# Attention column factors: from a scaling of the rows on POOL to a scaling on DVE behind the transposes

### What does this kernel compute?

```python
scores = jnp.einsum('bhlfc,bhmgc->bhlfmg', q, k) / jnp.sqrt(jnp.float32(c))
a = jax.nn.softmax(scores, axis=4)   # over m, 64 long
a = jax.nn.softmax(a, axis=5)        # over g, 16 long
z = jnp.einsum('bhlfmg,bhmgc->bhlfc', a, v)
```

### What was edited?

The tile is no longer multiplied by the column factors before the transposes. The transposes wait for the second exponential only, and PE transposes the 128 x 64 factors ("flip"), right behind the scores; ACT copies the flipped 64 x 128 factors twice, into the lower and the upper half of the partitions of `c_t`, between the first four and the last four far exponentials. DVE multiplies each transposed half from PSUM by `c_t` into `a_t`, in place of ACT's copy. The column sums begin with a tree on POOL (1024 to 512 to 256 elements) and DVE reduces 256 to 64. One more far sum goes from DVE to ACT's accumulator. In PE's list the preparation and "ask" now come behind the product with the tokens, which itself runs one step later, and directly ahead of the transposes. The flip is a third fill of `ps_t` in each step.

```diff
-    DVE_SUMS = 10
+    DVE_SUMS = 9
...
+        half_sum, part_sum = sb("a_half_sum", [P, T // 2]), sb("a_part_sum", [P, 2, T // 4])
+        col_sum, col_inv, c_t = sb("a_col_sum", [P, 2, L]), sb("a_col_inv", [P, 2, L]), sb("a_c_t", [P, 2, P])
...
-            return (n - 14) // UNIT if n % UNIT == 2 and 14 <= n and (n - 14) // UNIT < UNITS else None
+            return (n - 15) // UNIT if n % UNIT == 3 and 15 <= n and (n - 15) // UNIT < UNITS else None
 
         def ends(n):
 
-            u = (n - 16) // UNIT
-            return u if n % UNIT == 0 and n >= 16 and u % H == H - 1 and u < UNITS else None
+            u = (n - 17) // UNIT
+            return u if n % UNIT == 1 and n >= 17 and u % H == H - 1 and u < UNITS else None
...
             for n in range(END + 1):
+                if 0 <= n - 5 < N:
+                    add("flip", n - 5)
...
             def place(i):
-                if i >= 2:
-                    pe.wait_ge(emptied, i - 1)
+                if i >= 2 and kinds[i - 2][0] == "turn":
+                    pe.wait_ge(scaled2, nth[kinds[i - 2]])
+                elif i >= 2:
+                    pe.wait_ge(emptied, nth[kinds[i - 2]])
                 return ps_t[:, i % 2, :]
...
+            def flip(t):
+                out = place(fill["flip", t])
+                pe.wait_ge(col_inverted, t + 1)
+                transpose(nc, out[0:L, 0:P], col_inv[:, t % 2, :], k["ident"][:]).then_inc(filled, 1)
+
             def turn(t):
-                pe.wait_ge(scaled2, t + 1)
+                pe.wait_ge(exp2, t + 1)
...
                 if n < N:
                     score(n)
+                if 0 <= n - 5 < N:
+                    flip(n - 5)
+                if 11 <= n and (n - 11) // UNIT < UNITS:
+                    weigh((n - 11) // UNIT, (n - 11) % UNIT)
+                if joins(n) is not None:
+                    join(joins(n))
                 b, at = prepared(n)
                 if b is not None:
                     prepare(b, at)
                 if asked(n) is not None:
                     ask(asked(n))
-                if 10 <= n and (n - 10) // UNIT < UNITS:
-                    weigh((n - 10) // UNIT, (n - 10) % UNIT)
-                if joins(n) is not None:
-                    join(joins(n))
...
-            def turn_copy(t):
-                u, j = t // UNIT, t % UNIT
-                for half in range(2):
-                    i = fill["turn", t, half]
-                    act.wait_ge(filled, i + 1)
-                    if j == 0 and half == 0 and u >= 2:
-                        act.wait_ge(weighted, u - 1)
-                    nc.scalar.activation(a_t[:, u % 2, 4 * half:4 * half + 4, j * P:(j + 1) * P], ps_t[:, i % 2, :].rearrange("p (i q) -> p i q", q=P),
-                                         ACT.Copy).then_inc(emptied, 1)
+            def flip_copy(t):
+                i = fill["flip", t]
+                act.wait_ge(filled, i + 1)
+                if t >= 2:
+                    act.wait_ge(scaled2, 2 * (t - 1))
+                nc.scalar.activation(c_t[0:L, t % 2, :], ps_t[0:L, i % 2, 0:P], ACT.Copy)
+                nc.scalar.activation(c_t[L:P, t % 2, :], ps_t[0:L, i % 2, 0:P], ACT.Copy).then_inc(emptied, 1)
...
-            def far(t):
+            def far(t, groups):
...
-                for g in range(NEAR, F):
+                for g in groups:
...
-                if 0 <= n - 7 < N:
-                    turn_copy(n - 7)
                 if joins(n) is not None:
                     u_copy(joins(n))
                 if 0 <= n - 3 < N:
                     second(n - 3)
                 if 0 <= n - 1 < N:
-                    far(n - 1)
+                    far(n - 1, range(NEAR, NEAR + 4))
+                if 0 <= n - 5 < N:
+                    flip_copy(n - 5)
+                if 0 <= n - 1 < N:
+                    far(n - 1, range(NEAR + 4, F))
...
-            def columns(t):
-                pool.wait_ge(col_inverted, t + 1)
-                view = s[:, t % RING].rearrange("p (g m) -> p g m", g=F)
-                pool.tensor_tensor(view, view, col_inv[:, t % 2, None, :].to_broadcast([P, F, L]), ALU.mult).then_inc(scaled2, 1)
+            def tree(t):
+                pool.wait_ge(exp2, t + 1)
+                if t >= 1:
+                    pool.wait_ge(quartered, t)
+                pool.tensor_tensor(half_sum[:], s[:, t % RING, 0:T // 2], s[:, t % RING, T // 2:T], ALU.add).then_inc(halved, 1)
+                pool.wait_ge(halved, t + 1)
+                if t >= 2:
+                    pool.wait_ge(col_summed, t - 1)
+                pool.tensor_tensor(part_sum[:, t % 2], half_sum[:, 0:T // 4], half_sum[:, T // 4:T // 2], ALU.add).then_inc(quartered, 1)
...
+                if 0 <= n - 4 < N:
+                    tree(n - 4)
                 if 0 <= n - 2 < N:
                     rows(n - 2)
-                if 0 <= n - 5 < N:
-                    columns(n - 5)
...
             def column_sums(t):
-                dve.wait_ge(exp2, t + 1)
-                nc.vector.tensor_reduce(col_sum[:, t % 2], s[:, t % RING].rearrange("p (g m) -> p m g", g=F), AX.X, ALU.add).then_inc(col_summed, 1)
+                dve.wait_ge(quartered, t + 1)
+                nc.vector.tensor_reduce(col_sum[:, t % 2], part_sum[:, t % 2].rearrange("p (g m) -> p m g", m=L), AX.X, ALU.add).then_inc(col_summed, 1)
 
             def column_inverse(t):
                 dve.wait_ge(col_summed, t + 1)
                 if t >= 2:
-                    dve.wait_ge(scaled2, t - 1)
-                nc.vector.reciprocal(col_inv[:, t % 2], col_sum[:, t % 2]).then_inc(col_inverted, 1)
+                    dve.wait_ge(filled, fill["flip", t - 2] + 1)
+                nc.vector.reciprocal(col_inv[:, t % 2, :], col_sum[:, t % 2]).then_inc(col_inverted, 1)
+
+            def scale(t, half):
+                u, j = t // UNIT, t % UNIT
+                i = fill["turn", t, half]
+                dve.wait_ge(filled, i + 1)
+                if half == 0:
+                    dve.wait_ge(emptied, nth["flip", t])
+                if j == 0 and half == 0 and u >= 2:
+                    dve.wait_ge(weighted, u - 1)
+                nc.vector.tensor_tensor(a_t[:, u % 2, 4 * half:4 * half + 4, j * P:(j + 1) * P], ps_t[:, i % 2, :].rearrange("p (i q) -> p i q", q=P),
+                                        c_t[:, t % 2, None, :].to_broadcast([P, 4, P]), ALU.mult).then_inc(scaled2, 1)
...
                 if 0 <= n - 1 < N:
                     top(n - 1)
+                if 0 <= n - 7 < N:
+                    scale(n - 7, 0)
                 if 0 <= n - 2 < N:
                     row_sums(n - 2)
-                if 0 <= n - 5 < N:
-                    column_inverse(n - 5)
+                if 0 <= n - 7 < N:
+                    scale(n - 7, 1)
                 if 0 <= n - 2 < N:
                     row_inverse(n - 2)
+                if 0 <= n - 4 < N:
+                    column_sums(n - 4)
                 if 0 <= n - 1 < N:
                     shift(n - 1)
                 if 0 <= n - 4 < N:
-                    column_sums(n - 4)
+                    column_inverse(n - 4)
 
 
 def two_by_two(eng, count, step, depth, unroll=2):
```

More of the change, by code:

```diff
@@ L181, in attention @@
     PER_B = 2 * H * UNIT
-    END = N + 16
+    END = N + 17
     with ExitStack() as ctx:
@@ L193, in attention @@
         row_sum, row_inv = sb("a_row_sum", [P, 2, F]), sb("a_row_inv", [P, 2, F])
-        col_sum, col_inv = sb("a_col_sum", [P, 2, L]), sb("a_col_inv", [P, 2, L])
+        half_sum, part_sum = sb("a_half_sum", [P, T // 2]), sb("a_part_sum", [P, 2, T // 4])
+        col_sum, col_inv, c_t = sb("a_col_sum", [P, 2, L]), sb("a_col_inv", [P, 2, L]), sb("a_c_t", [P, 2, P])
         ps_s, ps_t = ps("a_ps_s", [P, 2, T]), ps("a_ps_t", [P, 2, 512])
@@ L200, in attention @@
         row_summed, row_inverted, scaled1, exp2 = sem("row_summed"), sem("row_inverted"), sem("scaled1"), sem("exp2")
-        col_summed, col_inverted, scaled2 = sem("col_summed"), sem("col_inverted"), sem("scaled2")
+        halved, quartered, col_summed = sem("halved"), sem("quartered"), sem("col_summed")
+        col_inverted, scaled2 = sem("col_inverted"), sem("scaled2")
         weighted, u_copied, joined, z_copied, based, added = sem("weighted"), sem("u_copied"), sem("joined"), sem("z_copied"), sem("based"), sem("added")
@@ L248, in attention @@
         fill = order_of_fills()
+        by_act, by_dve = [w for w in fill if w[0] != "turn"], [w for w in fill if w[0] == "turn"]
+        nth = {w: i + 1 for part in (by_act, by_dve) for i, w in enumerate(part)}
+        kinds = list(fill)
         @block.sync
@@ L274, in prepare @@
                 else:
-                    pe.wait_ge(emptied, fill["prepare", b, 1] + 1)
+                    pe.wait_ge(emptied, nth["prepare", b, 1])
                     for i in range(TILES):
@@ L282, in ask @@
                 out = place(fill["ask", u])
-                pe.wait_ge(emptied, fill["prepare", b, 3] + 1)
```

(18 more changed lines are left out.)

### What does the profiler show before the change?

How to read it: one execution, slowest core, us unless ns; L and a number is a source line. 1 busy time by engine, 2 the same in 40 slices (tenths; PEclk the granted TensorE clock), 3 DMA queues, 4 the chain that set the end, 5 groups by cost and what they waited for, 6 DMA issues and landing times. The chain is left out here.

```text
span 3825.9 us, 57306 instructions
## 1 busy us (share of the span) xinstructions
PE 3606.1 (94%) x14908; PEld 2095.1 (55%) x14908; DVE 3156.4 (83%) x4851; ACT 3321.9 (87%) x11394; POOL 2898.8 (76%) x2186
## 2 busy tenths in 40 slices
PE   7999999999999999999999999998877999999877
PEld 4555555555555555555555555554445777777556
DVE  6999999999999999999999999995336777776531
ACT  6999999999999999999999999996765777777531
POOL 4888888888888888888888888885653888888600
PEclk9999999999999999999999999999986999999768
DMA  1000000000000000000001000000001121112317
GB/s 45 1 1 1 12 1 1 12 1 1 12 1 1 1 12 1 1 12 1 1 1 29 1 1 1 1 1 1 1 3 42 56 58 56 58 56 59 108 66 250
DMA packets 73676, 92.27 MB, mean 24 GB/s; under 512 B 9868, under 2 KB 37587, under 8 KB 73363
## 3 DMA queue, kind: packets, MB, share of 16 engines
q1 hardware_dynamic: 72050, 87.40, 7.6%
q10 hardware_dynamic: 1312, 1.31, 0.1%
HBM read 79.78 MB, written 4.72 MB: 22 GB/s over the span
## 5 line engine op out<-in xcount | busy, mean ns | idle before, releaser
L409 ACT ACTIVATE a_s<-a_ps_s,a_minus_top 128x64 f32<-128x64 f32 x4096 | 1289.4, 653 | 5.5 <-DVE a_minus_top L495 5.4
L461 POOL TENSOR_TENSOR a_s<-a_s,a_row_inv 128x1024 f32<-128x1024 f32 x512 | 974.7, 1904 | 398.6 <-DVE a_row_inv L530 397.1
L466 POOL TENSOR_TENSOR a_s<-a_s,a_col_inv 128x1024 f32<-128x1024 f32 x512 | 1213.2, 2370 | 0.0
L409 ACT ACTIVATION_READ_ACCUMULATOR a_s<-a_ps_s,a_minus_top 128x1 f32 x3072 | 1030.2, 554 | 0.0
L295 PE MATMUL a_ps_s<-a_x_k,a_q_t 128*128 128x512 f32 x2048 | 992.2, 607 | 37.6 <-ACT a_s L409 10.0
L512 DVE TENSOR_REDUCE a_col_sum<-a_s 128x64 f32<-128x1024 f32 x512 | 994.3, 1942 | 0.0
L306 PE MATMUL a_ps_u<-a_a_t,x_tok 128*128 128x512 f32 x2048 | 962.3, 592 | 2.8 <-ACT a_u_t L386 2.8
L379 ACT ACTIVATE a_a_t<-a_ps_t 128x512 f32<-128x512 f32 x1024 | 722.8, 914 | 18.4 <-PE a_ps_t L36 18.3
L421 ACT ACTIVATE a_s<-a_s 128x1024 f32<-128x1024 f32 x512 | 700.5, 1368 | 0.4 <-POOL a_s L461 0.4
L36 PEld LDWEIGHTS a_ps_t<-ident,a_s 128*128 128x128 f32 x4096 | 475.4, 141 | 320.2 <-issue 260.9
L306 PEld LDWEIGHTS a_ps_u<-a_a_t,x_tok 128*128 128x128 f32 x2048 | 386.8, 190 | 480.0 <-issue 475.9
(11 more groups left out here) (240 smaller groups left out, 4588.3 us busy)
## 6 DMA issues: line engine op xcount, KB each, us to landing
m_reach<-sums SPq DMA_DIRECT2D x128, 256.0 KB, 3.2
ring_w<-in_L_ffn_weight SPq DMA_DIRECT2D x128, 256.0 KB, 7.9
x_in<-in_x SPq DMA_DIRECT2D x8, 512.0 KB, 4.4
x_tok<-in_x SPq DMA_DIRECT2D x16, 256.0 KB, 5.7
m_c_t<-m_bc_t SPq DMA_DIRECT2D x32, 128.0 KB, 2.3
out<-e_out SPq DMA_DIRECT2D x16, 256.0 KB, 2.3
y<-e_y_quad ACTq DMA_DIRECT2D x64, 4.0 KB
s_w_qkv<-in_L_conv_wk ACTq DMA_DIRECT2D x1, 512.0 KB, 4.8
```

The costliest lines, as they stand in the source:

```text
L409: last = nc.scalar.activation(s[:, t % RING, g * L:(g + 1) * L], ps_s[:, t % 2, g * L:(g + 1) * L], ACT.Exp, bias=minus_top[:, t % 2, g:g ...
L461: pool.tensor_tensor(view, view, row_inv[:, t % 2, :, None].to_broadcast([P, F, L]), ALU.mult).then_inc(scaled1, 1)
L466: pool.tensor_tensor(view, view, col_inv[:, t % 2, None, :].to_broadcast([P, F, L]), ALU.mult).then_inc(scaled2, 1)
```

### How long did it take before?

| what | value |
|---|---|
| time, median of 3 | 3828.15 us (3826.84 to 3836.11) |
| profiled execution: its own time / its span | 3827.67 us / 3825.9 us |
| busy over the span: PE, ACT, DVE, POOL | 94%, 87%, 83%, 76% |
| busy from 700 to 1300 us (600 us): PE, ACT, DVE, POOL | 588.1, 596.8, 577.3, 509.5 us |
| granted TensorE clock, 700 to 1300 us | 1.00 |
| POOL, rows times inverse row sums, mean of one | 1904 ns |
| POOL, tile times column factors, mean of one | 2370 ns |
| DVE, column sums (1024 in), mean of one | 1942 ns |
| DVE, inverse of 64 column sums, mean of one | 543 ns |
| DVE, shift (512 from PSUM), mean of one | 653 ns |
| POOL, addition of two 128x512, mean of one | 1273 ns |

### Faster or slower?

Change in run time: +0.26%.

The kernel after the change takes 3842.69 us (median of 7 runs, 3838.43 to 3845.29) against 3831.98 us for the kernel before (median of 7 runs, 3826.84 to 3839.11): the ratio is 1.0026, with a 95% interval of 1.0014 to 1.0037. It is slower by 5 to 14 us, and 10.7 us by the medians. The forecast was 3839 us.

A forecast was written before the change was run, and what follows sets the result against it. The prediction took PE alone to bound the changed kernel, with ACT, DVE and POOL at or below 4.6 us a tile. Terms of -70, -12, +56, +33 and +4 us summed to +11 us, giving 3839 us, range 3785 to 3885 us.

The forecast's parts named there:

- waiting in plain steps: Attention, PE ahead of the score passes: the wait for the far exponentials, 75 us in all, should nearly vanish, -70 us.
- waiting in steps with the query projection: PE, second half of the transposes: 127 waits of about 0.4 us for ACT's copy, 51 us against 18 us, +33 us.
- waiting in steps with the turn of a result: Attention, PE: the wait for the end's copy should shrink, -12 us.
- waiting in steps that prepare a batch: PE in the batch preparations: they behave like the query projection ahead of the transposes, +4 us.
- the passes that transpose the factors: PE's path: 512 flips at 0.109 us each, an eighth of the transposes' 0.87 us, +56 us.
- ACT bounded before, and its relief pays: Attention: ACT hardly idles, PE waits 75 us for it; 0.95 us of copies a tile go, about 0.5 and 0.1 come.
- From then on PE alone bounds: Attention after the change: ACT, DVE and POOL at or below 4.6 us a tile, PE about 4.8 us with batch work.
- The projection directly ahead of the transposes makes them wait: PE's list: ACT's copy takes about 0.85 us to the release, the first half covers only 0.43 us; +33 us.
- The forecast's rival, a gain down to about 3785 us,: ACT's ready results keep PE fed, the projection's wait stays small, others go: about 3785 us; faster by over 0.3% had 0.35.

### Why was the prediction right in its sum?

The main cause of the measured outcome: the change took the waiting for ACT out of PE's plain steps, those with only one tile's own passes (75 us), and PE, which is the bound from then on, got slightly more back to do and to wait for: 56 us for transposing the column factors ("flips", 512 passes of 0.11 us) and 37 us of waiting behind the query projection, which now stands directly ahead of the transposes. The forecast of 3839 us named both sides of this sum, and the chip gave 3842.7 us against 3832.0 us, 1.0026 times the kernel before (1.0014 to 1.0037). That is a small rest of large terms: the forecast gave a loss of over 0.3% the highest chance (0.42) and a change within 0.3% either way, as it came, the lowest (0.23).

The sum can be read from PE's steps, as the distance between the score passes of neighbouring tiles less what PE's passes take, scaled to all 512 tiles:

| term | forecast | from the steps, us |
|---|---|---|
| waiting in plain steps | -70 | 348 x 0.215 = 75 before, 0 after: -75 |
| waiting in steps with the query projection | +33 | 113 x 0.235 = 27 before, 113 x 0.567 = 64 after: +37 |
| waiting in steps with the turn of a result | -12 | 16 x 1.36 = 22 before, 16 x 0.53 = 8 after: -13 |
| waiting in steps that prepare a batch | +4 | 7 x 1.8 = 12 before, 7 x 2.6 = 18 after: +6 |
| the passes that transpose the factors | +56 | 512 x 0.11: +56 |
| sum | +11 | +11 (measured +10.7) |

The numbers in front are those of steps of each kind among the 512. The five steps that prepare a batch take 30.2 us together before and 30.7 us after, for 28.4 and 28.1 us of passes, seven times; they hold 14 of the 127 projections. In part the agreement is luck: for the projection the forecast put 51 us after (127 waits of 0.4 us) and 18 us before, where the steps show 64 and 27 us for 113 of them, and the two errors of 13 and 9 us mostly cancel.

Point by point:

- **ACT bounded before, and its relief pays.** Right. With the second exponential of the kernel before done on half of its columns, which took 0.43 us of ACT a tile off, the time fell from 3832.7 to 3744.9 us; with a quarter of the column sums off DVE it stayed (ratio 0.9995, 0.9986 to 1.0005). The relief in the change itself is smaller, by the starts 0.95 us of copies less 0.57 us for two copies of 64 x 128 and 0.09 us for one more sum, 0.29 us a tile; the forecast had about 0.35. After the change the plain step stands at 4.42 us, exactly PE's passes; that the relief of ACT alone did this, and not also the product's later place and the earlier start of the transposes, is likely but no run shows it.
- **From then on PE alone bounds.** Right. One more flip for each tile made the kernel 54 us slower, and leaving the flips out (ACT copies a constant in their place) made it 51 us faster, for 512 x 0.11 = 56 us of passes.
- **The projection directly ahead of the transposes makes them wait.** Right in the mechanism; the term was under-sized. The forecast had about 0.4 us for each wait: 0.85 us from the projection's last pass to the release of its buffer, less 0.43 us that the first half of the transposes covers. The steps show 0.57 us: the release took 0.94 us (ACT's copy starts 0.20 us after the first half of the transposes and takes 0.69 us, and the second half follows 0.05 us later), and the transposes behind the wait need 0.07 us more than in an unbroken row. With the projection between the halves of the product with the tokens, nothing else moved, the kernel took 3782.6 us instead of 3842.7 us and 0.9878 times (0.9861 to 0.9894) the kernel before. So it is this one place in PE's list that turns a gain of about 48 us into a loss of 11 us.
- **The forecast's rival, a gain down to about 3785 us,** asked that the wait at the projection stay small and the others go. The small wait didn't come by itself, but the kernel with the projection moved gives this time within 3 us.
- **Where the reading went on beyond the forecast:** the gains of the two repairs don't add. Without the flips and with the projection moved the time was 3765.2 us, 78 us less and not 111: ACT then reaches its copy of the projection too late for PE (0.32 us of waiting in such a step). The copies that stood in for those of the flips cost ACT 0.08 us a tile more than these, so part of the missing 33 us may be the run's own.

A page of the Trainium skill, "Perfetto Trace Analysis", in its section "Identifying the Most-Contended Engine", says that for VectorE, ScalarE and GpSimd the busy share fairly measures how close they are to their limit, but that TensorE's matmul busy share does not. This case agrees on both counts: ACT's 596.8 us of 600 named the bound of the kernel before, while PE showed 588.1 us when it waited in its plain steps and 587.6 us when it did so no more. Its waits and the starts of its passes told the two apart.

The same skill's page "TensorE: Matmul & The Clock Gate", in the part "PE-mode transpose", gives about 275 ns for a 128 x 128 transpose inside a kernel (its figure in isolation is for bf16; the tiles here are f32). The records here agree, with 273 ns in the median, but that is a length in the record: the next pass goes out 109 ns later, and about that is what a flip costs (54 us for 512 more of them is 105 ns each).

### What carries over to other kernels?

When an engine is relieved, price what the change puts on the engine that comes next, and by the distance between starts, not by the lengths of the records: here 512 passes of 0.11 us and one stall in every fourth tile ate the 0.22 us of waiting that three tiles of four held in the mean. A producer that fills one of two shared buffers should have other work of the same engine behind it, long enough for the copy that empties the buffer; here 0.86 us of independent passes in between were worth 60 us. And a repair is worth its full price only until the next engine is full: two repairs of 60 and 51 us gave 78 together, though part of the rest may be the slower copies of that run.

### What did the runs show of the hardware?

The length of an ACT instruction in the record was longer where ACT never idled. The far exponentials have the same form before and after, 128 x 64 from PSUM, and follow each other at the same distance of 0.29 us with the read of the sum (1505.18, 1505.46, 1505.76 us before; 1530.53, 1530.82, 1531.11 us after). Yet their mean length was 653 ns before and is 321 ns after, by these groups of the kernel after (second columns: busy us, mean ns of one, idle before):

```profile
L423 ACT ACTIVATE a_s<-a_ps_s,a_minus_top 128x64 f32<-128x64 f32 x4096 | 1187.0, 321 | 18.2 <-DVE a_minus_top L517 5.1
...
L436 ACT ACTIVATE a_s<-a_s 128x1024 f32<-128x1024 f32 x512 | 542.5, 1060 | 1.5 <-POOL a_s L478 1.5
...
L431 ACT ACTIVATE a_s<-a_s,a_q_bk 128x512 f32<-128x512 f32 x512 | 371.5, 726 | 0.0
```

The second exponential went from 1368 to 1060 ns and the near one from 1088 to 726 ns, with 0.95 and 0.61 us between starts in both. So a shorter record isn't a faster instruction, and a long mean on an ACT that never idles overstates what an instruction costs. Two other runs agree: in the kernel before with the second exponential halved, where ACT does idle, the far exponentials averaged 341 ns between 1000 and 2000 us; with the column sums cut instead, where it doesn't, 656 ns. The stretch builds up from one instruction to the next: in the kernel before, behind an idle time of 1.62 us ahead of 1502.29 us, their records grow from 0.34 us (at 1504.89) to 0.44 us (at 1510.69). Why it does is not shown.

A copy on ACT from PSUM of 64 x 128 takes 0.28 us between starts (1529.65 to 1529.93 us), where one of 128 x 512 took 0.475: a fourth of the columns, on half of the partitions, costs over half of the time, so replacing 0.95 us of copies by two small ones (0.57 us to the next start) frees only 0.38 us.
